# Transposes in TensorE's transposing mode, copies moved from GpSimd to ScalarE, and stores issued by two engines

**Trace summary.** How to read it: one execution, slowest core, us unless ns; L and a number is a source line. 1 busy time by engine, 2 the same in 40 slices (tenths; PEclk the granted TensorE clock), 3 DMA queues, 4 the chain that set the end, 5 groups by cost and what they waited for, 6 DMA issues and landing times.

```text
span 393.5 us, 16121 instructions
## 1 busy us (share of the span) xinstructions
PE 341.3 (87%) x7132; PEld 227.6 (58%) x7132; DVE 273.7 (70%) x452; ACT 210.8 (54%) x407; POOL 163.1 (41%) x127
## 2 busy tenths in 40 slices
PE   4995699999999999989999999998499998259980
PEld 4772346766666666666676666665334774025670
DVE  0554356977977887797787788766485999952561
ACT  1216356767677576766766767743378871003120
POOL 2002347464654646536546465523002552031641
PEclk9996899999999999999999999999989999858995
DMA  8300000000000000000000000000000000000223
GB/s 233 136 0 1 2 2 4 5 3 3 6 4 3 6 3 3 3 5 4 3 6 3 3 3 6 3 3 4 2 0 2 1 0 2 0 0 0 55 73 88
DMA packets 9220, 6.74 MB, mean 17 GB/s; under 512 B 576, under 2 KB 8896, under 8 KB 9152
## 3 DMA queue, kind: packets, MB, share of 16 engines
q1 hardware_dynamic: 9152, 5.71, 5.1%
HBM read 3.61 MB, written 2.10 MB: 15 GB/s over the span
## 4 chain that ended last, share of the span: by engine, by line
PE 75%; DVE 11%; issue 5%; ACT 4%; DMA 1%; SPq 1%; POOL 1%; DVEq 0%; ACTq 0%
PE st_both L744 14%; PE bank L820 7%; PE bank L843 5%; PE bank L833 5%; PE bank L853 4%; PE st_both L690 4%; PE st_both L757 4%; PE s_both L833 4%; PE bank L809 2%; PE bank L802 2%; PE s_both L695 2%; DVE lam_r L640 2%; DVE arena L638 2%; PE st_both L953 2%; PE st_both L910 2%
## 5 line engine op out<-in xcount | busy, mean ns | idle before, releaser
L301 POOL TENSOR_TENSOR arena<-kT,mat 128x512 bf16<-128x512 f32 x64 | 65.2, 1039 | 112.8 <-ACT kT L387 112.8
L543 DVE TENSOR_REDUCE neg_max<-s_both 128x16 bf16<-128x1024 f32 x64 | 78.4, 1224 | 41.7 <-PE s_both L728 41.7
L368 ACT ACTIVATE arena<-st_both 128x1024 f32<-128x1024 f32 x64 | 65.5, 1024 | 66.1 <-PE st_both L757 64.6
L744 PE MATMUL st_both<-arena,kT 32*64 32x256 f32 x1024 | 77.8, 395 | 4.3 <-ACT arena L368 3.2
L305 POOL TENSOR_TENSOR arena<-qT,mat 128x1024 f32<-128x1024 f32 x32 | 61.1, 1910 | 0.0
L550 DVE RECIPROCAL rden<-bank 128x128 f32<-128x128 f32 x32 | 30.6, 958 | 19.2 <-PE bank L833 17.8
L820 PE MATMUL bank<-arena 128*32 128x64 f32 x2048 | 41.8, 220 | 1.2 <-issue 1.2
L744 PEld LDWEIGHTS st_both<-arena,kT 32*64 32x64 f32 x1024 | 30.5, 130 | 17.6 <-issue 7.1
L820 PEld LDWEIGHTS bank<-arena 128*32 128x32 f32 x2048 | 34.7, 110 | 2.8 <-issue 1.6
L318 POOL COPY inp_b<-inp_r 128x512 f32<-128x512 f32 x8 | 17.4, 2181 | 39.7 <-DVE inp_r L616 39.7
L387 ACT ACTIVATE kT<-bank,vec 64x256 f32<-64x256 f32 x64 | 30.0, 469 | 4.7 <-PE bank L844 3.0
(11 more groups left out here) (140 smaller groups left out, 621.5 us busy)
## 6 DMA issues: line engine op xcount, KB each, us to landing
gate<-x SPq DMA_DIRECT2D x8, 256.0 KB, 4.9
out<-o_sb SPq DMA_DIRECT2D x32, 64.0 KB
mat<-mats SPq DMA_DIRECT2D x1, 676.0 KB, 5.3
inp_b<-bmats SPq DMA_DIRECT2D x1, 672.0 KB, 6.4
mat<-mats SPq DMA_DIRECT2D x1, 128.0 KB, 2.1
vec<-vecs SPq DMA_DIRECT2D x1, 5.0 KB, 5.4
```

What stands on the lines that cost most here:

```text
L301: nc.gpsimd.tensor_tensor(kbd_v[l][:, :, half], by_head(kT[l])[:, :, half], head_only[:, :, half], ALU.mult).then_inc(k_bd[l], 1)
L368: act.activation(P_row[:, v], st_both[:], ACT.Exp).then_inc(exp_done[l], 1)
L543: nc.vector.tensor_reduce(neg_max[:, :, v * 2 * QH:(v + 1) * 2 * QH], s_both[:].rearrange("p s (c k) -> p s c k", k=WTOK), AX.X, ALU.max, ...
L744: mm(st_win[rows_of[i // 2], i % 2, par], kT[l][quad[i], at_w], qbd_v[l][quad[i], :, at_w], start=par == 0, stop=False)
```

**Timings so far.**

| what | value |
|---|---|
| time, median of 3 runs | 399.2 us (397.58 to 400.41) |
| profiled execution, its own time | 395.29 us |
| span of the profile | 393.5 us |
| busy PE, DVE, ACT, POOL | 87%, 70%, 54%, 41% |
| granted TensorE clock, mean | 0.95 |
| L690, 64 matmul instructions, 128x128 | 16.9 us busy, weight loads 217 ns each |
| L922, 128x128, from 305 us on | 275 ns each, weight loads 192 ns each |
| L318 on GpSimd, 128x512, 8 times | 17.4 us busy, 2181 ns each |
| L446 on ScalarE, 128x512, mean | 1134 ns |
| two long scans, L638 and L640 | 331.30 to 349.01 us |

**Computes.**

```python
# x: (32 images, 16, 16, 64 channels) float32
def reference(x, ...):
    x = x + attention(_gn(x), w_qkv, b_qkv, w_o, b_o)   # windowed, then shifted and masked
    x = x + recurrence(_gn(x), Wi, bi, Wl, bl, Wg, bg, Wo, bo, gamma, beta)
    return x

def recurrence(x, ...):
    inp = silu(x @ Wi + bi)
    gate = silu(x @ Wg + bg)
    lam = sigmoid(x @ Wl + bl)
    inp = (1.0 - lam) * inp
    # _scan: h[t] = lam[t] * h[t-1] + inp[t]; _bidir: forwards plus backwards
    hiddens = _bidir(inp, lam, 0) + _bidir(inp, lam, 1)   # axis 0: images, axis 1: rows
    feat = layernorm(hiddens) * gamma + beta
    return feat * gate @ Wo + bo
```

**Change tried.** The product with the identity becomes a matmul with `is_transpose=True` in two places: the residual copy (the column permutation moves from the identity to the address pattern of the PSUM output) and the second half of the base (which now comes first, and the product with the gate accumulates on it). The copies of the scan input into the other order go from GpSimd to ScalarE, one chunk late in its loop. Of the four output transfers of a chunk, SyncE issues two and ScalarE the other two, behind its work for the chunk two later.

```diff
--- before.py
+++ after.py
@@ -195,7 +195,6 @@
         x_rows = x.rearrange("b h (w t) c -> (h w) b (t c)", t=2)
         out_rows = out.rearrange("b h (w t) c -> w h b (t c)", t=2)
         x2_v = x2[:].rearrange("p (g i e r) -> p g i r e", g=2, i=PAIRS, r=SIDE)
-        col_row = M["ident"].rearrange("p (r c) -> p c r", r=SIDE)
         x2_img = x2[:].rearrange("p (b t) -> p b t", t=HALF_TOK)
         x_win_v = x_win.rearrange("p (n t) -> p n t", t=TOK)
         P_v = P.rearrange("p (v s w r c) -> p v s w r c", v=2, s=2, w=2, r=2)
@@ -270,7 +269,7 @@
 
             for ch in range(CHUNKS):
                 wait(sp, o_done[ch % 2], ch // 2 + 1)
-                for b in range(CB):
+                for b in range(0, CB, 2):
                     sp.dma_start(out_rows[:, :, ch * CB + b, :],
                                  o_sb[ch % 2][:, b * HALF_TOK:(b + 1) * HALF_TOK]).then_inc(stored[ch % 2], DMA_INC)
             for s in stored:
@@ -309,13 +308,6 @@
             by_tok = lambda t: t.rearrange("p (b t) -> p b t", b=CB)
             by_chunk = lambda t: t.rearrange("p (t b) -> p b t", b=LEN_B)
             chunk = lambda t, ch: t[:, ch * CTOK:(ch + 1) * CTOK]
-
-            ir = inp_r[:].rearrange("p (b c r) -> p b c r", c=COLS, r=LEN_R)[:, :, :, 0:SIDE]
-            ib = inp_b[:].rearrange("p (c r b) -> p b c r", r=SIDE, c=COLS)
-            for ch in range(CHUNKS):
-                pool.wait_ge(inp_done, ch + 1)
-                cs = slice(ch * CB, (ch + 1) * CB)
-                nc.gpsimd.tensor_copy(ib[:, cs], ir[:, cs]).then_inc(inpb_done, 1)
 
             def add_base(ch):
 
@@ -433,6 +425,9 @@
                 act.activation(by_seq(lam_r[:], LEN_R)[:, seqs, 0:SIDE], by_seq(bank[4 + ch % 4][:], SIDE),
                                ACT.Sigmoid, bias=V["bl"]).then_inc(l_sb, 1)
 
+            inp_r_v = inp_r[:].rearrange("p (b c r) -> p b c r", c=COLS, r=LEN_R)[:, :, :, 0:SIDE]
+            inp_b_v = inp_b[:].rearrange("p (c r b) -> p b c r", r=SIDE, c=COLS)
+
             def to_base(ch):
                 act.wait_ge(base_done, ch + 1)
                 act.activation(chunk(base, ch), bank[6 + ch % 2][:], ACT.Copy).then_inc(base_sb, 1)
@@ -444,6 +439,10 @@
                     act.activation(chunk(gate, ch), bank[2 + ch % 2][:], ACT.Silu, bias=V["bg"]).then_inc(ig_sb, 1)
                     act.wait_ge(l_sb, ch + 1)
                     act.activation(ib[:, cs], lr[:, cs], ACT.Copy).then_inc(lamb_done, 1)
+                if 1 <= ch <= CHUNKS:
+                    act.wait_ge(inp_done, ch)
+                    cs = slice((ch - 1) * CB, ch * CB)
+                    act.activation(inp_b_v[:, cs], inp_r_v[:, cs], ACT.Copy).then_inc(inpb_done, 1)
                 if ch >= 2:
                     to_base(ch - 2)
 
@@ -457,11 +456,19 @@
                 act.wait_ge(var_done, ch + 1)
                 cols = slice(ch * 2 * CB, (ch + 1) * 2 * CB)
                 act.activation(std[:, cols], bank[6][:, cols], ACT.Sqrt, bias=ln_eps[:]).then_inc(dev_done, 1)
-            for t in range(CHUNKS + 1):
+
+            def store_odd(ch):
+                wait(act, o_done[ch % 2], ch // 2 + 1)
+                for b in range(1, CB, 2):
+                    act.dma_start(out_rows[:, :, ch * CB + b, :],
+                                  o_sb[ch % 2][:, b * HALF_TOK:(b + 1) * HALF_TOK]).then_inc(stored[ch % 2], DMA_INC)
+            for t in range(CHUNKS + 2):
                 if t < CHUNKS:
                     squares(t)
-                if t >= 1:
+                if 1 <= t <= CHUNKS:
                     deviations(t - 1)
+                if t >= 2:
+                    store_odd(t - 2)
 
 
         @block.vector
@@ -687,7 +694,9 @@
                     for i in range(2):
                         image = g * PAIRS + step * 2 + i
                         at_i = (g * 2 + i) * HALF_TOK
-                        mm(bank[slot][:, at_i:at_i + HALF_TOK], x_in_sb[:, image, :], col_row, start=True, stop=True)
+                        o = bank[slot][:, at_i:at_i + HALF_TOK].rearrange("p (c r) -> p r c", r=SIDE)
+                        mm(o, x_in_sb[:, image, :], M["ident"].rearrange("p (r c) -> p r c", r=SIDE),
+                           start=True, stop=True, is_transpose=True)
                 for i in range(2):
                     for t in range(2):
                         for g, rows in enumerate(rows_of):
@@ -918,8 +927,8 @@
                 for b in range(CB):
                     cs = slice(b * HALF_TOK, (b + 1) * HALF_TOK)
                     o = bank[6 + ch % 2][:, cs]
-                    mm(o, chunk(gate, ch)[:, cs], wout_beta[:], start=True, stop=False)
-                    last = mm(o, chunk(x2, ch)[:, cs], M["ident"], start=False, stop=True)
+                    mm(o, chunk(x2, ch)[:, cs], M["ident"], start=True, stop=False, is_transpose=True)
+                    last = mm(o, chunk(gate, ch)[:, cs], wout_beta[:], start=False, stop=True)
                 last.then_inc(base_done, 1)
             wait(pe, wbeta_done, 1)
             wait(pe, biased, 1)
```

**Effect.** Run time went down by 3.8%.

The changed kernel takes 381.14 us (median of 4 runs, 379.77 to 382.33) against 398.39 us before (median of 4, 394.85 to 400.41). The ratio is 0.9616, with a 95% interval of 0.9569 to 0.9664; the quotient of the two medians alone, 0.9567, lies just outside it. The measured time lies inside the forecast range of 378 to 392 us, 4.1 us under the forecast of 385.2 us. The profiled execution took 382.15 us, its span is 379.9 us, at a mean granted TensorE clock of 0.947 (0.950 before).

The account below looks back on a forecast made before the run. It took TensorE to bound the first stage, VectorE then ScalarE the third, and SyncE's serial issue the last; 8 + 2.5 + 3.5 = 14 us off 399.2 gave 385.2 us, range 378 to 392.

Parts of the forecast that it names:

- 8 us in the first stage: First stage, bound by TensorE: 32 identity transposes in the transposing mode save 0.25 us each, 8 us.
- 2.5 us in the third: Third stage: eight chunks save some 0.3 us each once scan-input copies leave GpSimd; with the edges 2.5 us.
- 3.5 us in the last: Last stage: two engines issuing output transfers halve SyncE's queue of 24 transfers in 16.64 us; net 3.5 us.
- nothing in attention: Attention, between the changed stretches, was forecast not to change.
- the claim that the weight load holds the instruction: First stage: each identity product is two instructions of 0.25 us, little more than their weight load of 0.22 us.
- one instruction of 0.25 us: First stage: the transposing mode was taken to need one instruction with one load, about 0.25 us, for each transpose.
- The strongest way to slower: Half TensorE clock makes first-stage steps 4 us, ScalarE's 1.13 us copies lengthen the third 1.5 us; near 405 us; slower: 0.04.
- ScalarE became the limit: Third stage: with the added copy at 0.91 us, ScalarE comes to 3.5 us a chunk and replaces VectorE as limit.
- 0.3 us for every chunk: Third stage: each of eight chunks saves some 0.3 us, from VectorE's 3.8 us to ScalarE's 3.5 us.
- the last tile ready 3.7 us earlier: Last stage: with two issuers the last output tile is ready near 384.5 us instead of 388.2.
- about 1 us lost on ScalarE: Last stage: ScalarE's waits for finished output tiles delay its squares by about 1 us.
- the wait on the seventh chunk: Last stage: the last tile's transfers take 1.2 us less to issue, but wait on chunk 6; no size given.

**Why the prediction was right, and where its steps missed.**

**The whole.** The forecast was 14 us off, by 8 us in the first stage, 2.5 us in the third and 3.5 us in the last, with nothing in attention. The time fell from 398.4 to 381.1 us; by the ratio of 0.9616 that is 15.3 us. The profiled pair shows 11.0, 3.4 and 2.6 us gained in these stages, and 3.4 us lost in attention. So all three sizes missed and a loss was not foreseen. In the profiled pair the sum, 13.6 us, is close to 14 only because the misses point both ways, and that part is luck.

**Main cause: the first stage, and for a reason that the forecast had only in half.** TensorE bounds that stage, and four residual transposes fell from 2.03 to 0.59 us a step. Done alone, the new form of the residual copy took the kernel to 385.2 us from 396.3 (ratio 0.9764, 0.9697 to 0.983), the bulk of the whole gain. The forecast put the 0.25 us of an instruction down to its weight load of 0.22 us and gave all of the gain to the mode. The runs show two causes, each of which nearly halves the time. Reading the identity in order instead of with a stride of eight f32 elements, with no mode, took the step from 2.03 to 1.09 us and ended the stage at 23.8 us instead of 30.8: 7 us. The mode alone, with the strided read kept, took it to 1.06 us and the stage to 23.9 us. Both took it to 0.59 us and 19.8 us. The rows of the four forms (product and mode with the strided read, then product and mode with the read in order):

```profile
24.70 2.03 PE st_both L690 x8
19.68 1.06 PE st_both L690 x4
19.52 1.09 PE st_both L690 x8
11.72 0.59 PE st_both L698 x4
```

So the step of the forecast that failed is the claim that the weight load holds the instruction. The trace of the kernel before already spoke against it: in the base, the same identity product with the same two weight loads, of 192 ns each, went by at 0.11 us an instruction on the chain of waits:

```profile
306.15 0.22 PE bank L921 x2
306.37 0.22 PE bank L922 x2
```

The identity is read in order there. There a load of 192 ns fitted into 0.11 us from start to start, so its duration overlaps with other work. What the forecast costed as one instruction of 0.25 us measured 0.147 us, and the term came out at 11.0 instead of 8 us.

The Trainium skill's page "SBUF — State Buffer", section "Door 1: The DMA port swizzle", says that reads run at full rate while consecutive accesses stay in one line of 16 bytes, four f32, and slow down when each crosses to a new line. The runs agree in direction: a stride of 32 bytes cost 0.254 against 0.136 us an instruction. The same section says that any non-contiguous PSUM access significantly slows down matmuls. Here it cost about a third: the transposing instruction took 0.147 us with the permuted write, and 0.11 us in the base of the changed kernel, where the write is in order (305.19 to 305.30 us in its timeline):

```profile
305.19 0.27 PE L930 MATMUL bank<-mat,x 128*128 128x128 f32 x1
305.30 0.39 PE L931 MATMUL bank<-wout_beta,gate 128*128 128x128 f32 x2
```

**The granted clock did not fall in the first stage.** The strongest way to slower in the forecast was that shorter transposes would leave TensorE idle often enough for half clock there, together with a full 1.13 us on ScalarE for each copy. The windows of the changed kernel (stretch and length in us, then busy time of PE, PEld, DVE, ACT and POOL, then granted clock, DMA share and GB/s) show full clock there, with TensorE busy 14.62 of 15 us; the clock is lower only behind the stage, where TensorE has little to do:

```profile
5.00:20.00 15.00, 14.62 (x162) 11.61 (x162) 10.70 (x36) 4.36 (x8) 0.00 (x0) 1.00 0.60 184
20.00:24.00 4.00, 0.52 (x5) 0.29 (x4) 3.15 (x16) 3.94 (x9) 1.46 (x4) 0.78 0.00 0
```

The Trainium skill's page "TensorE: Matmul & The Clock Gate", section "Part 4: PE-mode transpose", says that transposing does not count as busy for the clock in the way that products do. Sixteen window instructions stand between every four transposes here, and the clock stayed full; this kernel has no long stretch of transposes alone that would test the sentence. The copies cost ScalarE 0.94 us from start to start, not 1.13.

**The third stage: right mechanism, gain 3.4 us instead of 2.5.** VectorE's backward scan took 1.97 us beside GpSimd's copy and 1.26 us without it, and ScalarE became the limit at 3.54 us a chunk, as forecast (3.5 us). VectorE by itself came to 3.1 us (from 297.26 to 300.35 us, before it has to wait), where the forecast had 3.2 us; its own figures, 3.8 less 0.71, give 3.1. With the copies put back on GpSimd the scan was at 1.97 us again, the chunks 3.80 us apart, and the whole at 0.9753 of the kernel before instead of 0.9616. The steady part is worth 2.2 us (from the second chunk's backward scan to the long scan, 22.1 us before and 19.9 after). The term was mis-sized ahead of it. The forecast counted 0.3 us for every chunk, but at the start VectorE does not yet wait for ScalarE and gains in full: 0.71 us on the first backward scan, and 0.56 us on its product for the second chunk, which had run beside the first copy. Together that is the other 1.25 us. The product, before and after:

```profile
302.92 1.25 DVE L616 SCALAR_TENSOR_TENSOR inp_r<-lam_r,arena 128x512 f32<-128x512 f32 x1
295.33 0.69 DVE L623 SCALAR_TENSOR_TENSOR inp_r<-lam_r,arena 128x512 f32<-128x512 f32 x1
```

The base's transposes also carry part: with the base alone put back as products, in one run, the stage was 1.2 us longer. They help only because the copies moved too; with the copies on GpSimd, the shorter base did not shorten the run of chunks at all (22.1 us from the second chunk's backward scan to the long scan with either form of the base). The two gains therefore don't add.

The Trainium skill's page "SBUF — State Buffer", section "SBUF: two separate sides", says that VectorE, with two SBUF inputs, and a reading GpSimd take turns on a shared pair of ports, and that the one that comes second is fully blocked. The trace agrees that the two disturb each other, by 0.71 us for the backward scan. The forward scan, which starts 0.03 us ahead of the copy, keeps its 1.29 us with and without it. Whether the blocking is full, no run here shows.

**The last stage: 2.6 us instead of 3.5.** Two issuers do shorten the queue. With SyncE issuing everything again, the stretch from the centring of the third chunk to the end was 31.6 us, as before the change, against 29.0 us. In five traces with one issuer it is 31.6 to 31.8 us, in three with two issuers 29.0, 29.4 and 29.8 us; 2.6 us is thus the top of 1.8 to 2.6. The stretch ahead of it has to be left out of the count: it takes 12.9 us in three of the eight traces and 11.2 us in the other five, with one issuer or with two, as the granted clock has it. The forecast had the last tile ready 3.7 us earlier, its transfers 1.2 us shorter and about 1 us lost on ScalarE, which leaves 3.9 us and not the 3.5 it took; what the wait on the seventh chunk costs it did not size. In the traces, counted from that same centring product, the last tile came 1.9 us earlier (23.7 instead of 25.6 us) and the tail behind it was 0.7 us shorter. Two sizes were off, both on ScalarE. It issues the transfers in order with its own work: (counting chunks from 0) it waits for the finished tile of chunk 4 until 369.0 us, issues two, computes the squares of chunk 7, and only at 371.30 begins to issue chunk 5's second transfer. From there to its landing it takes 3.20 us, where the last such transfer before the change took 2.25 us. And in the pairs issued at 363.78 and 369.00 us, while SyncE issues too, the second transfer takes 0.85 us to issue and the first 0.61. Against the same mark the squares of chunk 7 started at 19.7 us instead of 17.6 us: 2.1 us of delay, where the forecast had "about 1 us". This delay counts for more than the landing, for which the last tile waited only 0.29 us, against 2.40 us before:

```profile
374.62 0.69 DVE L673 TENSOR_TENSOR o_sb<-inp_r,arena 128x512 f32<-128x512 f32 x1 [0.29 <-DMA out<-o_sb]
```

**Attention, 3.4 us longer in the profiled pair, is not shown to come from the change.** The code of that stage is untouched. From the last group scale of the first stage to the last bias of the statistics it took 248.4 us before and 251.9 us after. Over all eight traces of this study it lies near one of two values: 247.7, 248.0 and 248.4 us in three of them, 251.9 to 252.9 us in five. Among the five is the kernel before with nothing but the mode on one line (252.9 us); among the three is the kernel with the residual copy changed in full (247.7 us). So no part of the change sorts them. In the changed kernel's trace 2.3 us of the loss lie in a stretch at half clock as attention ends, at 264 to 272 us: the last piece, from the statistics of the last pair but one to the first bias, takes 13.3 us there and 11.0 us before. The windows of that stretch, with the granted clock third from the right:

```profile
264.00:268.00 4.00, 2.55 (x28) 1.27 (x28) 0.88 (x2) 0.91 (x1) 0.00 (x0) 0.57 0.02 4
268.00:272.00 4.00, 3.83 (x80) 2.60 (x84) 0.24 (x1) 1.27 (x3) 0.00 (x0) 0.57 0.00 0
```

The kernel before had a clock of 1.00 up to 284 us, the end of its attention. But the kernel before with only the new address patterns, and no transposing mode, had the same stretch (0.59 and 0.56, and 13.4 us for the piece) and still took only 248.0 us in all. So the stretch of half clock does not sort the eight traces either. What makes the clock fall in one execution and not in the other, and what makes the rest of the difference, stays open. The medians and the ratio rest on whole times, and no run shows how much of such a loss is in them.

**What to carry to other kernels.**

Cost a small f32 matmul by the distance between starts in the chain of waits, and compare two places where the same product runs: a factor of two between them points at the address pattern, not at the weight load. A permutation folded into the identity is not free where it makes the moving operand strided; read in order and permute on the way into PSUM, and set the transposing mode on pure transposes, since each gain comes on top of the other. A second engine that issues transfers in program order with its own arithmetic gives back part of what it saves; putting each issue where its tile is already finished should save that, which no run here tried. And before two traces of a stage are compared, compare the granted clock in them: here it moved the untouched part of the last stage by 1.7 us, two thirds of what the second issuer gained.

**What the hardware did that I had not expected.**

- A strided read of the moving operand (stride 32 bytes) nearly doubles a 128-column f32 matmul: 0.254 against 0.136 us an instruction as a product, 0.265 against 0.147 us in the transposing mode.
- In the first step of the first stage the window products take 1.80 to 1.91 us in every trace, and 1.02 us from the third step on, though the granted clock reads 1.00 from 5 us on. The in-order transposes double with them (2.05 against 1.09 us as a product, 1.09 against 0.59 us in the mode); the strided ones hardly change (2.17 against 2.03 us, 1.15 against 1.06 us). That fits a limit in the strided read and not in TensorE's own pace; no run isolates it.
- The transposing mode needs one instruction for an f32 transpose where a product needs two, at about the same time each: 0.11 us an image against 0.22 us in the base. The Trainium skill's page "TensorE: Matmul & The Clock Gate", section "Terms", has the mode at 4x for f32; here it is 2x by instructions, and the measurement decides.
- The weight load of a 128x128 f32 operand shows at 140 ns under the transposing mode and at 208 ns under the product, median over the steps.
